# Loops written out, peaks ahead of rows on SyncE's queue, and a new order on GpSimd and ScalarE

### What does this kernel compute?

```python
h = _layernorm(x) * (1 + ca) + sa
q, k, v = (h @ w_qkv.T + b_qkv)                       # 16 heads of 8
write_lines = exterior(h_prev @ w1_write.T, h @ w2_write.T)   # per head, 6 values
read_lines = exterior(h @ w1_read.T, h @ w2_read.T)
incidence = einsum('bqhp,bkhp->bhqk', read_lines, write_lines @ J6)
logits = q @ k.T * scale + incidence * decay ** (i - j) * past * bias_scale
x = x + ga * (softmax(causal(logits)) @ v @ w_out.T + b_out)
h = _layernorm(x) * (1 + cb) + sb
# each token: the 2 best experts of h @ Wg, weights by softmax over the 2
x = x + gb * sum_of_two_experts(weight * (silu(h @ W1[e]) * (h @ W2[e])) @ W3[e])
```

### Which lines change?

Four things. `iterations` writes out all bodies from -4 to NB + 3, where before the bodies 4 to 27 ran in a loop of two bodies. On SyncE the peaks of the second half of `b` are sent ahead of the second half's rows of `b + 1`. On GpSimd `split_peaks(b, 1)` comes before the second norm's `inverse_std`, and the four scatters are set at other places among the operations of slots 4 to 6. On ScalarE the second norm's `normalise` moves from slot 1 to slot 2, and the middle part of the dimensions from slot 6 to slot 7.

```diff
 def iterations(engine, body):
-    for b in range(-4, 4):
-        body(b, b % 2)
-    with engine.Fori(2, NB // 2 - 2) as i:
-        body(i * 2, 0)
-        body(i * 2 + 1, 1)
-    for b in range(NB - 4, NB + 4):
+    for b in range(-4, NB + 4):
         body(b, b % 2)
...
                 def body(b, par):
+                    if live(b):
+                        load_peaks(b, par, 1)
                     if live(b + 1):
                         load_rows(b + 1, 1 - par, 1)
-                    if live(b):
-                        load_peaks(b, par, 1)
                     if live(b + 2):
                         store_lines(b + 2, par)
...
-                        if p == 1 and live(b - 2):
-                            normalise(b - 2, shift2, rs2, nb2, xhat2, ready["norm2"], normed2)
                         if p == 2 and live(b + 2):
                             wait(act, line_rested, b + 2)
                             nc.scalar.activation(line_part[:, 1, :], line_rest[:], ACT.Copy).then_inc(line_mid.sem, 1)
+                        if p == 2 and live(b - 2):
+                            normalise(b - 2, shift2, rs2, nb2, xhat2, ready["norm2"], normed2)
...
-                        if p == 6 and live(b + 3):
+                        if p == 7 and live(b + 3):
                             wait(act, dim_rested, b + 3)
                             nc.scalar.activation(dim_part[:, 1], dim_rest[:], ACT.Copy).then_inc(dim_mid.sem, 1)
...
-                        if p == 0 and live(b - 2):
-                            inverse_std(b - 2, var2, mv2, ve2, nm2, norm_step2, rs2, rstd2, nb2, shift2, normed2)
                         if p == 1 and live(b):
                             split_peaks(b, 1)
+                        if p == 1 and live(b - 2):
+                            inverse_std(b - 2, var2, mv2, ve2, nm2, norm_step2, rs2, rstd2, nb2, shift2, normed2)
...
                         if p == 4 and live(b - 3):
                             count_run(b - 3)
                             scatter_ready(b - 3)
+                            scatter(b - 3, 1 - par, 0)
                         if p == 5 and live(b + 1):
                             split_peaks(b + 1, 0)
+                        if p == 5 and live(b - 3):
+                            scatter(b - 3, 1 - par, 1)
                         if p == 5 and live(b + 3):
                             line_values(b + 3)
...
+                        if p == 6 and live(b - 3):
+                            scatter(b - 3, 1 - par, 2)
                         if p == 6 and live(b + 4):
                             inverse_std(b + 4, var, mv1, ve1, nm1, norm_step, rs1, rstd, nb1, shift, normed)
+                        if p == 6 and live(b - 3):
+                            scatter(b - 3, 1 - par, 3)
                         if p == 7 and live(b - 2):
                             number(b - 2, par)
...
-                        if p >= 4 and live(b - 3):
-                            scatter(b - 3, 1 - par, p - 4)
```

### What did one profiled run look like?

The page is one execution under the profiler, slowest core; times in us unless marked ns, Lnnn a source line. Parts: engine busy times, 40 slices in busy tenths (PEclk is TensorE's granted clock), DMA queues, the critical chain, the costliest instruction groups (busy, mean ns, idle before and its releaser), DMA issues. The chain is left out here.

```text
span 1278.8 us, 33824 instructions
## 1 busy us (share of the span) xinstructions
PE 1005.7 (79%) x9409; PEld 781.9 (61%) x9410; DVE 916.2 (72%) x2382; ACT 730.5 (57%) x1612; POOL 849.5 (66%) x1493
## 2 busy tenths in 40 slices
PE   2358898888888888888888888888851988888867
PEld 1246676666666666666666666666640777776653
DVE  5038898888988787898888888888844554545436
ACT  2436676666666676666767667665442444444430
POOL 7566677878778787787888788786332455555540
PEclk9989999999999998999999999999985999999998
DMA  9156555555546554545555555545214222222229
GB/s 281 32 153 176 143 138 150 154 152 136 140 125 166 145 150 132 141 130 148 157 153 139 137 150 158 152 134 149 75 34 133 61 76 72 73 72 72 67 69 364
DMA packets 205990, 169.09 MB, mean 132 GB/s; under 512 B 56945, under 2 KB 183409, under 8 KB 205809
## 3 DMA queue, kind: packets, MB, share of 16 engines
q1 hardware_dynamic: 194400, 143.21, 41.3%
q0 software_dynamic: 8704, 18.04, 4.7%
q10 hardware_dynamic: 2832, 7.20, 1.5%
HBM read 90.81 MB, written 76.78 MB: 131 GB/s over the span
## 5 line engine op out<-in xcount | busy, mean ns | idle before, releaser
L807 DVE TENSOR_REDUCE peak<-pre 128x6 f32<-128x768 f32 x256 | 243.3, 950 | 83.2 <-PE pre L647 82.1
L1039 ACT ACTIVATE PT<-sc 128x768 f32<-128x768 f32 x256 | 206.8, 808 | 155.9 <-DVE sc L795 152.7
L1528 POOL DMA_INDIRECT yab<-y_out,xt x136 | 130.6, 960 | 139.0 <-DVE y_out L1474 96.6
L632 PE MATMUL sc<-queries,KT 128*128 128x256 bf16 x512 | 142.6, 278 | 95.0 <-DMA queries<-peakT 44.9
L795 DVE TENSOR_TENSOR sc<-sc,tt 128x512 f32<-128x512 f32 x256 | 177.9, 695 | 39.9 <-PE sc L634 34.6
L828 DVE TENSOR_TENSOR tt<-inc,decay 128x512 f32<-128x512 f32 x256 | 173.9, 679 | 0.3 <-PE inc L621 0.3
L1210 POOL DMA_INDIRECT xg<-stage,slot_i x128 | 134.2, 1048 | 58.1 <-issue 39.4
L647 PE MATMUL pre<-causal,identb 128*128 128x256 bf16 x512 | 143.5, 280 | 0.0
L646 PE MATMUL pre<-KT,queries 120*128 120x256 bf16 x512 | 142.4, 278 | 0.0
L634 PE MATMUL sc<-identb,causal 128*128 128x256 bf16 x512 | 141.0, 275 | 0.0
L632 PEld LDWEIGHTS sc<-queries,KT 128*128 128x128 bf16 x512 | 50.1, 98 | 143.8 <-ACT PT L1039 75.3
(11 more groups left out here) (263 smaller groups left out, 2817.6 us busy)
## 6 DMA issues: line engine op xcount, KB each, us to landing
KT<-kq_rows SPq DMA_DIRECT2D x64, 480.0 KB
queries<-kq_rows SPq DMA_DIRECT2D x64, 336.0 KB
kq_rows<-dim_part SPq DMA_DIRECT2D x64, 192.0 KB, 2.2
kq_rows<-line_part SPq DMA_DIRECT2D x64, 144.0 KB
QI<-kq_rows SPq DMA_DIRECT2D x64, 144.0 KB
xt<-xg SPq DMA_DIRECT2D x136, 65.0 KB
kq_rows<-dim_part SPq DMA_DIRECT2D x64, 128.0 KB, 2.2
kq_rows<-line_part SPq DMA_DIRECT2D x64, 96.0 KB
```

What stands on the lines that cost most here:

```text
L632: nc.tensor.matmul(sc[:, n, 0:T], KT[par][:, h, 0:P], QF[par][:, h, :], start=True, stop=False)
L807: nc.vector.reduce_max(peak[half][:, i:i + 2, 0:3], pre[:, :, 0:3 * P].rearrange("p n (g k) -> p n g k", g=3), AX.X)\
L1039: nc.scalar.activation(PT[p % 4][:], sc[:, :, 0:3 * P], ACT.Exp).then_inc(exped.sem, 1)
L1528: nc.gpsimd.indirect_dma_start(yab, bass.IndirectOffsetOnAxis(xt[r][:, D:D + 1].bitcast(i32), 0), y_out[r % 8][:], None).then_inc(y_sent[r ...
```

### How fast was the old version?

| | before |
| --- | --- |
| median of three runs | 1286.29 us |
| profiled execution | 1280.61 us |
| its span | 1278.8 us |
| PE busy | 1005.7 us (79%) |
| DVE busy | 916.2 us (72%) |
| POOL busy | 849.5 us (66%) |
| ACT busy | 730.5 us (57%) |
| mean granted TensorE clock | 0.96 |

### What was predicted before the run?

TensorE was taken to pace the attention stage, its largest idle group the scores' wait for the peaks. A net 1.3 us x 31 = 40 us saved gave 1246 us, range 1218 to 1280.

### What happened to the run time?

Change in run time: -1.8%.

The changed kernel takes 1262.71 us, the median of 10 runs (1254.19 to 1268.49), against 1286.4 us (10 runs) before: the ratio is 0.9816, with a 95% interval from 0.9789 to 0.9843. It is faster by 1.8%, or 23.7 us. Its profiled execution has a span of 1257.4 us, 21.4 us less than before.

What follows compares the result with a forecast made beforehand.

Steps and rivals of the forecast that it cites:

- The peaks' wait: Attention stage, TensorE: scores wait for peaks queued behind 960 KB of rows, 44.9 us in 31 waits; peaks first.
- The clock behind the wait: In the 5.2 us behind the peaks' wait the granted clock is 0.67, an estimated 1.7 us of work lost.
- The rows' new wait: Second half's rows, issued later, land near 511.5, TensorE arrives near 509.7; about half the gain returns as waiting.
- Writing out the iterations at zero: Writing out the loop's bodies gains nothing, since SyncE's queue starts show no extra time at the loop's turn.
- The split, the scatters and the dimensions at zero: Early split brings maxima forward little; spreading scatters gives zero; delayed dimension stores have about 3 us until the peaks' issue.
- The sum: Attention stage: net 1.7 us in the batch shown, less in others; taken as 1.3 us x 31 = 40 us.
- The way to the other side: Rows sent 3.5 us later, mixed with line stores, make pre-scores wait 3 us or more: 1302 us; slower 0.12.

### Why was the prediction right, and where its sizes were off?

The main cause of the 1.8% is the order of two transfers on SyncE's queue, together with the written-out bodies. With the order of the peaks and rows put back, the changed kernel took 1298.92 us, ratio 1.01; with only the new order in the old loop, 1276.72 us, ratio 0.9926; with only the bodies written out, 1.0002; with these two alone, 1265.09 us, ratio 0.98, which is the changed kernel's 0.9816. The new places on GpSimd and ScalarE together add nothing that the runs resolve; the interval of the kernel without them, 0.9726 to 0.9874, would hide some 0.7% either way.

**The peaks' wait.** The prediction said that the scores wait for the peaks because these stand behind 960 KB of rows, and that this goes. Right. TensorE's wait for the peaks fell from 42.5 to 1.8 us between 100 and 900 us, and came back at 51.6 us (200 to 800 us) when only the order was put back. The Trainium skill says the same of the queue, in "DMA: Bandwidth & Descriptors", section "Queues, rings and completion order": on each DMA engine the descriptors of a ring are consumed in order. The trace agrees: before, over 22 waits between 200 and 800 us, the scores started a median of 6.8 us behind the rows' issue and 4.6 us behind the peaks' own. With the peaks first and the bodies written out, where 9 waits for peaks were left, it was 2.35 us behind the peaks' issue.

**The clock behind the wait.** It said that a wait costs a second time through a granted clock of 0.67 behind it, and put 1.7 us on it in one batch. The direction was right, but the term was too large: a clock of 0.98 over a batch of 27.2 us is a loss of some 0.5 us, and not 1.7. The mean granted clock from 200 to 800 us rose from 0.98 to 1.00, and TensorE's busy time per batch fell from 513.98 / 600 x 27.23 = 23.3 us to 534.28 / 600 x 25.76 = 22.9 us: 0.4 us per batch. The other 1.1 us of the 1.47 us gained per batch is idle time that went.

**The rows' new wait.** It said that about half of the gain comes back as a wait for rows, which it had take at most 7.3 us to land. With the new order alone in the old loop this was stronger than said: 44.4 us of waits for rows from 200 to 800 us, in both halves, more than the 33.5 us of waits for peaks that went. The time from the rows' issue to a waiting pre-score was 7.0 us, so the term was right and the place was underrated. With the new order and the bodies written out it was 31.3 us, or 1.35 us per batch, near the 1.8 us that the prediction has for one batch. In the whole change it is 5.1 us, 0.2 per batch; TensorE waits for other things there, as the paragraph on the scatters says.

**Writing out the iterations at zero.** This step failed. The argument was that the queue's starts show no extra time where the loop turns. That is so, and the bodies written out alone gave 1.0002, but the loop costs elsewhere. From the peaks' issue to the rows' on SyncE's queue the median is 1.48 us before, 1.52 with the new order alone and 1.49 in the changed kernel with its loop back, and 1.14 to 1.15 us written out. With the peaks first this stretch comes twice a batch. As long as the peaks stand behind the rows, nobody waits for that. With the peaks first, the rows pace the batch, and it counts: a batch took 26.75 us looped and 25.93 us written out, with no other difference, and the ratios are 0.9926 and 0.98.

Where pre-scores wait for rows, the gap lies in a chain that goes round twice a batch: with the new order alone a waiting pre-score starts a median of 7.01 us behind the rows' issue, the next peaks go out 4.66 us behind the pre-score and the next rows 1.52 us behind the peaks; with the bodies written out too these are 6.86, 4.57 and 1.15 us. Twice the sums are 26.4 and 25.2 us, beside batches of 26.75 and 25.93 us. In the mean the gap is 1.63 and 1.34 us, so the two gaps make 2 x 0.29 = 0.6 us of the 0.82 us; the rest has no cause shown. TensorE's idle time put down to its own issue is the same in both, 7.5 and 7.6 us. Inside the whole change the loop costs less: put back alone it gave 1269.94 us, ratio 0.9868, and that interval (0.9824 to 0.9913) overlaps the changed kernel's (0.9789 to 0.9843). Between the two issues stand five waits, whose values are worked out from the loop's register in one case and are constants in the other. That this is what makes the gap longer in the loop is read from the code and was not tested by itself.

**The split, the scatters and the dimensions at zero.** Right as far as the times resolve, though the first was doubted on the way. With the inverse deviation back ahead of the split the changed kernel took 1253.72 us, ratio 0.9783: the split began 1.7 us later behind the last maxima, the transposition on TensorE stayed at 4.0 us behind them, and the rows left a median of 0.1 us later. With the dimensions' middle part back in slot 6 the ratio was 0.9756. The scatters exchange one brake for another: with the old places the waits for rows were 30.6 us and DVE was busy 535.4 of 600 us, with the new ones 5.1 us and 563.8 us, for a batch of 25.91 and 25.76 us. TensorE's waits for ScalarE and DVE go the other way, 26.4 and 55.0 us. Two small operations on DVE grew by 26 us, `slot_i` from 5.8 to 21.9 us and `hot` from 4.9 to 15.1 us, beside 28 us in all; the others, up and down, nearly cancel. The later place of the second norm's `normalise` on ScalarE was not put back alone in the changed kernel; it was left out with all the others, at 0.98.

**The sum.** Forecast were 1.3 us x 31 = 40 us, measured 23.7. Per batch the size was near: 1.47 us over the 24 bodies between the line stores of bodies 4 and 28, which is 35.2 us. That is in part luck: the clock was put at 1.7 us in one batch and gave 0.4, and the rows' new wait at 1.8 us and took 0.2 in the whole change, and the two misses nearly cancel. It does not hold for 31 batches: in the filling of the pipeline the profile shows no gain (0.8 us lost), and behind body 28 there were 5.3 us more. The last 7.7 us are the experts' stage, which took 295.8 to 313.8 us over eleven profiles with the same code: 295.8 to 300.8 in the four looped kernels, 298.9 to 313.8 in the seven written out, so that they may be scatter or in part a cost of the longer program. 35.2 - 0.8 - 5.3 - 7.7 = 21.4 us, the difference of the two spans.

**The way to the other side.** That rows sent later and mixed with line stores would make each pre-score wait 3 us or more did not come: the longest wait for rows was 3.2 us, and the mean 1.2 us (21.4 / 18).

What stays open: why the change with the rows first is slower than the bodies written out alone (1.01 against 1.0002), what the 5.3 us behind body 28 are (over the eleven kernels that stretch takes 119.9 to 125.6 us, and the kernel before is its shortest), and whether the experts' stage is longer in the written-out program.

### What carries over to other kernels?

On a queue that serves several consumers, put the small transfer that is wanted first ahead of the large one, and then look at what the large one's delay is bounded by: here 36 us in one setting were 9.5 us in another, because the delayed rows became the pace. A part that measures as nothing alone can be more than half of a gain (the written-out bodies: 1.0002 alone, 0.9926 to 0.98 on top of the new order) once another part makes its path critical, so test parts with the main cause in place and not only one at a time. And check every small reorder that rides along: of the four here, none could be shown to help, neither the three that were put back one at a time nor all four left out together.

### What did the runs show of the hardware?

Small DVE operations grew from under 0.2 to over 1 us without any wait being shown, when they fell on a GpSimd operation. In the changed kernel from 200 to 800 us `slot_i` took 1.60 us in 12 of 24 batches, each time behind the same GpSimd operation (`line_part`, 1.65 us) and with its end within 0.05 us of that one's; in the other 12 it took 0.16 to 0.24 us. Two more examples, of the changed kernel and of before, GpSimd's operation first:

```profile
540.85 1.65 POOL L1132 TENSOR_TENSOR line_part<-line_rest,line_part 96x768 bf16<-96x768 f32 x1
541.20 1.35 DVE L878 TENSOR_TENSOR slot_pick<-hot,slot_at 128x32 f32<-128x32 f32 x1
```

```profile
518.86 1.16 POOL L1146 TENSOR_TENSOR dim_rest<-dim_val,dim_part 128x512 f32<-128x512 f32 x1
519.38 0.66 DVE L915 CAST topf<-topi 128x16 f32<-128x16 uint32 x1
```

DVE's operation ends with GpSimd's each time: 542.55 beside 542.50, and 520.04 beside 520.02. The Trainium skill, "SBUF — State Buffer", section "SBUF: two separate sides", says that the two engines share a port pair that is an exclusive lock for the whole instruction of whichever starts first (on DVE's side an operation with two inputs in SBUF, or one in a two-port mode), while the other fully blocks. The trace agrees in the first example, which has two inputs: GpSimd's operation started first, and the shortest of the same DVE operation in that kernel takes 0.18 us. `topf` and `slot_i` have one input and behave alike (0.17 and 0.16 us at their shortest); in which mode they run no trace shows. Such time is counted as DVE's busy time, so "94% busy" holds some waiting.

In a loop SyncE needed a median of 1.48 to 1.52 us from the issue of one transfer to that of the next behind five waits, and 1.14 to 1.15 us with the bodies written out. A transfer of 12 KB was used 2.35 us behind its issue when it went out first, and 4.6 us behind its issue when 960 KB had been issued 2.7 us ahead of it on the same queue (medians of 9 and 22 waits).
